# The destination lookup's one-hots made by ScalarE a window ahead, and one comparison on VectorE written as a tensor_tensor

**Trace summary.** One profiled execution on the slowest core, in us unless ns is written; L12 is line 12 of the kernel. 1 busy time (PEld: TensorE's weight loads), 2 busy tenths in 40 slices (PEclk: granted clock), 3 DMA queues, 4 the chain that ended last, 5 costly groups with the idle time before them and its releaser, 6 DMA issues. The chain is left out here.

```text
span 7390.5 us, 106532 instructions
## 1 busy us (share of the span) xinstructions
PE 5076.3 (69%) x22377; PEld 3586.4 (49%) x22378; DVE 5292.2 (72%) x15432; ACT 646.8 (9%) x2432; POOL 5362.9 (73%) x5624
## 2 busy tenths in 40 slices
PE   7577777777776777777777777695666666666660
PEld 5355555555554545555555555463444444444440
DVE  4666666666667866666666666796777777777779
ACT  4000000000000500000000000130000000000004
POOL 1677777777775577777777777586777777777757
PEclk8677777777777877777777777797888888888885
DMA  8444444444443644444444444364555555455534
GB/s 181 128 135 135 135 135 135 135 135 135 135 136 98 175 136 135 136 135 135 135 135 135 135 135 135 104 198 138 141 141 141 141 141 141 141 141 141 141 102 134
DMA packets 584523, 1017.27 MB, mean 138 GB/s; under 512 B 228364, under 2 KB 381665, under 8 KB 583844
## 3 DMA queue, kind: packets, MB, share of 16 engines
q0 software_dynamic: 242256, 675.99, 34.0%
q1 hardware_dynamic: 271074, 270.32, 12.2%
q10 hardware_dynamic: 70514, 65.01, 2.8%
HBM read 941.47 MB, written 69.28 MB: 137 GB/s over the span
## 5 line engine op out<-in xcount | busy, mean ns | idle before, releaser
L905 POOL DMA_INDIRECT e_rows<-table,e_idx x4992 | 4864.2, 974 | 1581.5 <-issue 1402.8
L963 PE MATMUL e_p_mm<-e_rows,e_onehot 128*128 128x264 f32 x9984 | 3239.0, 479 | 369.6 <-DVE e_rows L1057 369.6
L963 PEld LDWEIGHTS e_p_mm<-e_rows,e_onehot 128*128 128x128 f32 x9984 | 2228.8, 235 | 990.7 <-issue 563.1
L1057 DVE TENSOR_TENSOR e_rows<-e_rows,e_p_e 128x1024 f32<-128x1024 f32 x1248 | 1505.1, 1206 | 0.0
L1049 DVE TENSOR_TENSOR e_onehot<-e_col,e_p_iota 128x512 f32<-128x512 bf16 x1248 | 836.5, 670 | 99.9 <-issue 99.8
L1110 DVE TENSOR_TENSOR e_srcm<-e_p_one,e_mask 64x128 f32<-64x128 f32 (+1 forms) x312 | 89.2, 286 | 985.0 <-PE e_p_one L991 984.9
L959 PE MATMUL e_p_mm<-zeros 1*128 1x264 bf16 x1248 | 321.5, 408 | 649.1 <-DVE e_rows L1057 649.1
L1149 DVE SCALAR_TENSOR_TENSOR e_top<-e_mask,e_p_small,e_seg 64x128 f32<-64x128 bf16 (+1 forms) x312 | 109.7, 352 | 734.1 <-PE e_p_small L1009 734.1
L942 ACT ACTIVATE e_rows<-e_gap 128x64 f32<-128x64 f32 (+1 forms) x312 | 85.5, 274 | 5433.1 <-DVE e_gap L1181 5433.1
L1001 PE MATMUL e_p_one<-ad_parts,e_onehotT 128*128 x4992 | 538.0, 185 | 0.5
L997 PE MATMUL e_p_small<-ident,e_fwd 64*1 64x64 f32 (+1 forms) x624 | 96.1, 234 | 619.6 <-DVE e_bwd L1115 562.6
(11 more groups left out here) (211 smaller groups left out, 5385.9 us busy)
## 6 DMA issues: line engine op xcount, KB each, us to landing
e_onehotT<-rel_rows SPq DMA_DIRECT2D x312, 512.0 KB
e_rows<-table,e_idx POOLq DMA_INDIRECT x4992
e_mask<-mask_rows SPq DMA_DIRECT2D x1664, 20.0 KB
table<-n_row ACTq DMA_DIRECT2D x196, 130.0 KB, 3.0
n_looprow<-table SPq DMA_DIRECT2D x196, 128.0 KB, 2.4
table<-n_row ACTq DMA_DIRECT2D x98, 132.0 KB, 1.8
n_node<-in_x_pad SPq DMA_DIRECT2D x98, 128.0 KB, 3.9
n_resrow<-in_x_pad SPq DMA_DIRECT2D x98, 128.0 KB, 2.6
```

Of the source, the lines that this page charges most:

```text
L905: pool.indirect_dma_start(rows[k][:, g, 0:TW], None, table[L], bass.IndirectOffsetOnAxis(ap=idx[k][:, g:g + 1], axis=0)).then_inc(s_gat[k] ...
L963: ins = nc.tensor.matmul(p_mm[:, bass.ds(region, MW)], onehot[:, g, :], rows[k][:, g, :], start=False, stop=True, skip_group_check=True)
L1057: return nc.vector.tensor_tensor(feats, feats, p_e[:, g4, :].unsqueeze(3).to_broadcast([P, 4, H, C]), ALU.mult)
```

**Old kernel.**

- time, median of 3 runs: 7399.34 us (7394.27 to 7400.3)
- the profiled execution's own time: 7392.37 us
- its span: 7390.5 us
- busy: GpSimd (POOL): 5362.9 us, 73%
- busy: VectorE (DVE): 5292.2 us, 72%
- busy: TensorE matmul (PE): 5076.3 us, 69%
- busy: ScalarE (ACT): 646.8 us, 9%
- mean granted TensorE clock, full speed = 1: 0.776

**Reference program.**

```python
alpha = leaky_relu(a_src[src] + a_dst[dst])
m = jax.ops.segment_max(alpha, dst, num_segments=n_nodes)
e = jnp.exp(alpha - m[dst])
denom = jax.ops.segment_sum(e, dst, num_segments=n_nodes)
w = e / jnp.clip(denom, 1e-16)[dst]
out = jax.ops.segment_sum(w[:, :, None] * h[src], dst, num_segments=n_nodes)
```

**Change tried.** ScalarE makes `onehotT` from the loaded numbers in place as relu(1 - (x - p)^2), in two activations, for the window after the one whose source columns it has just copied; the first window's are made at its start. VectorE's `tensor_scalar` on `onehotT` is gone, and its comparison into `first_row` is a `tensor_tensor` with a broadcast operand.

```diff
+    minus_pidx, one_col = sbuf(top, "minus_pidx", [P, 1], F32), sbuf(top, "one_col", [P, 1], F32)
...
+            nc.gpsimd.iota(minus_pidx[:], [[1, 1]], 0, -1, allow_small_or_imprecise_dtypes=True)
+            nc.gpsimd.memset(one_col[:], 1.0)
...
             def _(act):
+                def lookup_rows(k, turns, done):
+
+                    act.wait_ge(s_ld[k], turns * N_LOAD)
+                    nc.scalar.activation(onehotT[k][:], onehotT[k][:], ACT.Square, bias=minus_pidx[:, 0:1]
+                                         ).then_inc(st["square"], 1)
+                    act.wait_ge(st["square"], done)
+                    nc.scalar.activation(onehotT[k][:], onehotT[k][:], ACT.Relu, bias=one_col[:, 0:1], scale=-1.0
+                                         ).then_inc(st["onehotT"], 1)
+
                 def body(w, k, turns, ago, first):
                     now, past = ago(0), ago(1)
+                    if first:
+                        lookup_rows(k, turns, now)
                     act.wait_ge(s_gat[k], turns * (16 * G))
                     wait(act, st["srcT"], past)
                     nc.scalar.copy(srcc[:], rows[k][:, :, D:D + H].rearrange("p g h -> p h g")).then_inc(st["compact"], 1)
+                    if not (isinstance(w, int) and w == WINDOWS - 1):
+                        lookup_rows((k + 1) % BUFS, count(act, turns + (k + 1) // BUFS), count(act, now + 1))
                     act.wait_ge(st["gap"], now)
...
                     nc.vector.tensor_tensor(srcm[:], p_src[0:HG, 0:P], m[0:HG, 0, :], ALU.add).then_inc(st["masked"], 1)
-                    nc.vector.tensor_scalar(onehotT[k][:], onehotT[k][:], pidx[:, 0:1], None, ALU.is_equal
-                                            ).then_inc(st["onehotT"], 1)
...
-                    nc.vector.tensor_scalar(first_row[:], p_iota[0:1, 0:P], col[k][0:1, 0, 0:1], None, ALU.is_equal)
+                    nc.vector.tensor_tensor(first_row[:], p_iota[0:1, 0:P], col[k][0:1, 0, 0:1].to_broadcast([1, P]),
+                                            ALU.is_equal)
```

More of the change, by code:

```diff
@@ L801, in build_program @@
               "gap", "expo", "erow", "first_y", "first_l", "first_d", "fdist", "fmat", "factor", "rescaled",
-              "msg0", "msg1", "msg2", "msg3", "settled", "added")
+              "msg0", "msg1", "msg2", "msg3", "settled", "added", "square")
     st = {n: sem("e_" + n) for n in STAGES}
```

**Forecast.** The prediction took GpSimd's gather issues to bound the windows and removed only their stretch beside VectorE's comparison: 7399 - 103 = 7296 us, likely between 7268 and 7385 us, faster by over 0.2% with 0.85.

**Outcome.** Run time stayed within half a per cent, up by 0.31%.

The changed kernel takes 7421.56 us (7402.33 to 7428.93, 10 runs) beside 7396.73 us (7393.41 to 7401.22, 10 runs) for the kernel before: a ratio of 1.0031, 95% interval 1.0021 to 1.0041. It is slower by 25 us. The profiled execution took 7445.75 us, 24 us above the median, so its trace shows the loss larger than the median does.

The account below looks back on a forecast made before the run.

Parts of the forecast that it names:

- GpSimd sets the pace: In the windows, GpSimd's 4992 gather issues and their gaps were taken as the limit, 6446 of the 7390 us.
- 20.7 us a window: Length of a window as GpSimd's gathers set it: 6446 us over 312 windows.
- a way to gain little: VectorE and TensorE's own loop already as slow as the gathers: time near 7390 us; within 0.2% given 0.07.
- 0.7 us of shorter chain: VectorE's chain loses about 0.7 us a window between the source maximum's first two steps, so should keep up with faster gathers.
- The stretch goes: 0.33 us a window: Gather issue overlapping VectorE's comparison takes 1.33 us instead of 0.95; the change removes this, 0.33 us a window taken off.
- Times 312 windows: The 0.33 us a window was taken off in all 312 windows: 103 us.
- ScalarE starts the exponential late: ScalarE, held in order by the next window's late loads: 1 us a window gives 7608 us; slower given 0.08.
- estimate 1.9: ScalarE's two added activations of 2048 columns: 1.9 us each, 3.9 us a window, against some 17.6 us idle before the exponential.

**Why the prediction was wrong.**

**What decided the outcome.** The forecast was 7296 us, a gain of 103; measured were 7421.56 us, a loss of 25. The main cause is where the third layer's loop stands in VectorE's program. The change took 19 instructions out ahead of it, and VectorE's sequencer now stops a second time at each turn, six instructions behind the loop's head, for 2.6 us in the median; in the kernel before it didn't. That the stop is a second fetch of the program is read from packets of the instruction queue, one of which starts 1.8 to 2.2 us before the sequencer resumes. In the profiled runs the third layer rose from 2106.1 to 2217.6 us. With 19 tiny memsets ahead of that loop and nothing else altered the changed kernel took 7333.52 us, 0.9903 of the kernel before; and the kernel before, with 237 memsets that put its loop at the same bad place, took 7511.79 us, 1.014. The forecast had no term for code that moves when instructions go; by the medians of the changed kernel with and without the 19 memsets that was worth 88 us.

**"GpSimd sets the pace."** Half right. GpSimd indeed had no slack: 974 ns an issue, gaps of 0.30 us. (The forecast's 20.7 us a window spreads over the windows what GpSimd waits at the layers' starts, 34.1 us in one case; the steady pace was 20.45 us.) But a busy engine without waits doesn't show that the others have slack. With a plain comparison of 0.67 us put back on VectorE, in a form that doesn't hold GpSimd, the issues stayed short (953 ns) and the kernel took 0.9989 of the kernel before, 0.1% less: VectorE and TensorE then need 20.41 to 20.45 us a window, the pace of the kernel before. So the gain in the first two layers came from both parts, the shorter issues and the shorter chain. The forecast named this as a way to gain little, and then let 0.7 us of shorter chain be enough for all three layers.

**"The stretch goes: 0.33 us a window."** The forecast took this off because the gather issue that meets VectorE's fast comparison (the `tensor_scalar` that the change takes out) took 1.33 us instead of 0.95. Right for two layers: 20.45 and 20.47 us fell to 20.14 and 20.17, by 0.31 and 0.30 us, 63 us in all. That VectorE's fast comparison holds the issues was confirmed: put back on spare data in VectorE's idle time, it stretched one to 1.83 us, and the changed kernel with it took 7472.11 us, 1.0096 of the kernel before. The Trainium skill, "SBUF — State Buffer", section "Who interferes with whom", has this as a lock on a shared port pair that goes to the one that issues first, and blocks the other, for the whole instruction. The trace bears out that one holds up the other, but not by the same length each time: there the issue was held 0.88 us beside a comparison of 0.73, in the kernel before 0.38 us beside the same 0.73. Both times the issue had begun first (0.28 us ahead, and 0.47). It goes the other way too; third layer of the kernel before:

```profile
5674.58 0.94 POOL L905 DMA_INDIRECT e_rows<-table,e_idx  x1 [0.30 <-issue]
5675.08 0.97 DVE L1111 TENSOR_SCALAR e_onehotT<-e_onehotT,pidx 128x2048 bf16<-128x2048 bf16 x1
```

Here the issue that began 0.50 us ahead took its usual time, and the comparison took 0.97 us instead of 0.73. So the order of the starts doesn't tell which of the two is held. When in its time an issue uses the ports no row shows.

**"Times 312 windows."** The sum took the 0.33 us off in all three layers. This step failed too: it holds for 208 windows. Even with the 19 memsets, which put the loop back at its old place, the third layer gained nothing, 2106.4 us beside 2106.1. VectorE's chain is shorter there too, but by the rows TensorE gives it back at a lower granted clock. The third layer, 5200 to 6900 us (us, then busy us and count of PE, PEld, DVE, ACT, POOL, then granted clock, DMA share, GB/s), kernel before and changed kernel with the 19 memsets:

```profile
5200.00:6900.00 1700.00, 1176.06 (x5312) 820.11 (x5312) 1248.02 (x3487) 91.79 (x332) 1295.15 (x1329) 0.83 0.50 141
```

```profile
5200.00:6900.00 1700.00, 1229.52 (x5314) 860.50 (x5313) 1193.42 (x3403) 417.92 (x498) 1271.03 (x1330) 0.81 0.51 141
```

As many matmuls take 53 us more, 0.64 us in each of 83 windows, about what VectorE's chain had lost. That the one pays for the other is read from the rows and wasn't tried by a run.

**"ScalarE starts the exponential late"**, the way to a slower time that the forecast named, did not happen: each activation took 2.0 us (estimate 1.9), ScalarE still waited 7.8 us for the gap, and the kernel with ScalarE's work and VectorE's fast comparison on spare data took 7402.22 us, 0.9993 of the kernel before. The range's upper end, 7385 us, allowed for a gain not made, but not for a loss elsewhere.

**How the 111 us of the third layer divide** isn't settled to the end. VectorE's wait at each turn of its loop, once in three windows, grew from 3.5 to 5.4 us, 1.9 us in each of 33 turns, 63 us. Most of the rest stands in the window behind that wait, which grew from 20.16 to 21.44 us in the mean. It seems to go with TensorE's clock, whose granted mean from 5200 to 6900 us fell from 0.83 to 0.77. The second quarter of products in one window of the third layer in each kernel (6013.85 us on before, 6004.75 us on after; columns as above):

```profile
6013.85:6015.90 2.05, 2.05 (x10) 1.57 (x9) 1.95 (x5) 0.00 (x0) 1.74 (x2) 1.00 0.45 113
```

```profile
6004.75:6008.38 3.63, 3.63 (x10) 2.83 (x10) 2.68 (x6) 0.00 (x0) 1.80 (x2) 0.53 0.28 75
```

The first runs at a granted clock of 1.00 (2.4 GHz), the second mostly at the lower level (1.2 GHz), after a first quarter at 0.52 and 0.50. These are single windows, and no run separates the clock from the wait.

**What to carry to other kernels.**

A change that adds or takes away an engine's instructions moves every loop behind them in that engine's program; before a small loss is put down to the change's idea, compare the start of each loop's first instruction, stage by stage, and try the kernel with a few harmless instructions ahead of the loop. An engine that is never seen waiting isn't by that the only limit: see whether the others wait for it, and if not, count on having to shorten both. A fast comparison on VectorE beside indirect DMAs from GpSimd costs the issue's hold besides its own length, and placing it in VectorE's idle time can cost more.

**What the runs showed of the hardware that was not expected.**

At each turn of the third layer's loop VectorE's sequencer stops for 3.4 us in the median in the kernel before, in part behind work that VectorE still has. Where the loop stands in a bad place it stops again six instructions later, for 2.6 us in the median in the changed kernel and 2.5 us in the kernel before with 237 memsets (that a block of 8192 bytes ends there is read from the packets). At one turn in three windows of one layer that was worth 88 us of 7400 by the medians.

One 0.73 us comparison stretched the issue that it met by 0.38 us at one place of the window and by 0.88 us at another, and at a third was itself stretched to 0.97 us.

The third layer's pace hardly followed what was taken away: it took 2106.1 us before, when GpSimd never waited for a buffer, 2106.4 with shorter issues and VectorE's chain 0.6 us a window shorter, and 2106.1 with shorter issues and a plain comparison in the chain; in both of these GpSimd had waits of up to 1.9 us. What pins it there stays open.
